# Values first into y's sums, the product with the state after them, between the two halves of W1

## The chip, the cores and the metric

The kernel runs on one core of a Trainium2 chip. The metric is the device time of one execution in microseconds (us). Three runs of the kernel before gave 745.46, 746.64 and 746.76 us; the median is 746.64 us.

## What is computed

The input is X of 2 x 2048 tokens with 128 features. Two branches work on its normalised rows and are added to it: four layers of retention with a feed-forward block, and a mixture of eight experts with top-1 routing. The change lies in the retention layers:

```
for i in range(4):
    x = layer_norm(X) * scale + bias
    Q = rotate(x @ Wq[i]);  K = rotate(x @ Wk[i]);  V = x @ Wv[i]      # 8 heads of 16
    Y = einsum((Q K^T) * Dm, V)         # Dm: decay gamma^(n-m) for n >= m, else 0
    Y = (Y - mean(Y)) / sqrt(var(Y) + eps) * gn_scale + gn_bias
    Yr = (silu(x @ Wg[i]) * Y) @ Wo[i] + X
    X = gelu(layer_norm(Yr) @ W1[i]) @ W2[i] + Yr
```

The decay lets Y be taken in two parts for a piece of 64 tokens: the causal products within the piece times V (here called the values), and Q times a running state of all earlier pieces (the product with the state). Both are sums into the same place.

## The kernel before, in words

All is float32. The 4096 tokens are 8 groups of 512; four layers make 32 items of work, and `run_steps` goes through steps t = -1 to 34. In one step each engine works on items at different stages: item t+1 is projected (q, k, v, gate), item t gets its scores, values and product with the state, item t-1 the variance of its heads and their reciprocal roots, item t-2 Wo, the second layer norm and W1, item t-3 W2. The eight experts run as one block after step 0. Every engine has its own program, written out by hand in a fixed order, with semaphores between them; nothing is scheduled by a tool. PSUM's eight banks are shared out by the table `BANK_USES`; `free(name, t)` waits until the last reader of that bank is done. Banks 3 and 4 hold y alone (`y_bank(a)`, a = 0 and 1 for even and odd pieces of 64 tokens).

The instructions that the change and the prediction speak of:

- `scores` (L492, TensorE): 64 matmul records into s0 to s3. VectorE masks them (`causal_scores`, L769, tile probs) and raises `probs_ready[r]`.
- VectorE then makes `smask` (L769): the state, spread over a 128-row matrix, 1024 elements a row. It waits for the scan of the state (`scanned`) and raises `smask_ready`.
- `transposes("t2", ...)` (L386, tile xhat2; the profile prints it as xhat): four transposes, followed by ScalarE's x2T (L716), the input of W1.
- `earlier(par)` (L501, TensorE): the product with the state, 32 matmuls, 64 records, in array tiles of 128 rows x 32 columns. It opens y's sums (`start=i < 2`) and raises `inter_done`.
- `values(par, pairs)` (L512, TensorE): 64 matmuls in two calls, 128 records, in tiles of 64 x 32; the second call raises `av_done`.
- `w1a`, `w1b` (L391, tile x2T): the two halves of W1, each one float32 matmul of 512 columns, two records, on the whole 128 x 128 array. They raise `w1a_psum` and `w1b_psum`.
- `rt` (L386, tile rstdx), `tq` and `tk` (L386, tile qk), `sums` (L522, tiles of 64 x 32), then in the next step `var` (L551), `wo` and `w2` (L391), `t1` (L386, tile xhat), `scores`.
- ScalarE: after rstdx (L683) it waits for `av_done` and copies and squares y (L727, L728, `y_ready`), then the two Gelus (L733 waits for `w1a_psum`, L735 for `w1b_psum`), the copies of q and k (L739, L740, L743), the half sums of the state (L747, L749), and the next item's xhat (L670), for which `t1` waits.

A float32 matmul shows as two records on PE and two weight loads on PEld. TensorE's order in one step around the change is t2, earlier, values, w1a, w1b, rt, tq, tk, sums.

Of the kernel before, what the change touches and what calls it, by code (L numbers as in the profile page):

```python
# [17 lines left out]
HP = P // 2  # L18
# [60 lines left out]
def retention_moe(nc, x, wqkv, wg, wo, w1, w2, ln, gn, gate, ew1, eb1, ew2, eb2,  # L79
# [21 lines left out]
    with ExitStack() as ctx:  # L101
        def sb(name, shape, dt=F32):
            return ctx.enter_context(nc.sbuf_tensor(name, shape, dt))
# [44 lines left out]
        qT = sb("qT", [P, 2, 3, GT])  # L148
        kT = sb("kT", [P, 2, GT])
        probs = sb("probs", [P, 4, 2 * GT // 2])  # L150
# [34 lines left out]
        def room(at, *shape):  # L185
# [42 lines left out]
            tq_psum, tk_psum, kv_psum, av_done, inter_done = (sem(n) for n in (  # L228
                "t1_psum", "t2_psum", "var_psum", "v_psum", "g_psum", "w1a_psum", "w1b_psum", "rt_psum", "w2_psum",
                "wo_psum", "tq_psum", "tk_psum", "kv_psum", "av_done", "inter_done"))  # L230
# [23 lines left out]
        def place(name):  # L254
            return bank[BANK_USES[PLACE[name]][1]]

        def y_bank(a):
            return bank[3 + a]
# [33 lines left out]
        def layer_of(i):  # L292
            return i // NG
# [16 lines left out]
        def cols(j, n=P):  # L310
            return slice(n * j, n * j + n)
# [72 lines left out]
        def _(pe):  # L384
# [5 lines left out]
            def mm(dst, lhsT, rhs, start=True, stop=True):  # L390
                return pe.matmul(dst, lhsT, rhs, start=start, stop=stop)  # L391
# [80 lines left out]
            def free(name, t):  # L472

                got = last_use(BANK_USES[PLACE[name]][1], PLACE[name], t)
                if got is not None:
                    pe.wait_ge(*got)
# [7 lines left out]
            halves = [slice(0, HP), slice(HP, P)]  # L484
# [12 lines left out]
            def earlier(par):  # L497

                for i in range(SUBS):
                    for r in range(4):  # L500
                        last = pe.matmul(y_bank(i % 2)[cols(r, 32), cols(i // 2, HP)], smask[:, r, :, i],  # L501
                                         qT[:, par, 2, cols(i, HP)], start=i < 2, stop=False,
                                         tile_position=(0, 32 * r), skip_group_check=True)
                return last

            def values(par, pairs):

                for j in range(GC):
                    for m in range(2):
                        for r in pairs:  # L510
                            for a in range(2):
                                last = pe.matmul(y_bank(a)[cols(r, 32), cols(j, HP)],  # L512
                                                 vpad[halves[a], par, j, cols(2 * r + m, 32)],
                                                 probs[halves[a], r, cols(2 * j + m, HP)], start=False, stop=m == 1,
                                                 tile_position=(HP * a, 32 * r), skip_group_check=True)
                return last

# [26 lines left out]
            def step(t, par, n):  # L544
                sp_, sa, sg, sf, sh = stages(t)
                if sg:
                    free("var", t)
                    pe.wait_ge(y_ready, n(-1))
                    for j in range(GC):
                        for q in range(4):  # L550
                            last = pe.matmul(place("var")[cols(q, 32), cols(j, H)], ysq[:, cols(4 * j + q, 32)], blockmean,  # L551
                                             start=True, stop=True, tile_position=(0, 32 * q))
                    last.then_inc(var_psum, 1)
                if sf:
                    free("wo", t)
                    pe.wait_ge(zT_ready, n(-2))
                    for j in range(GC):
                        last = mm(place("wo")[:, cols(j)], zT[:, cols(j)], row(wo_all, layer_of(t - 2)))
                    last.then_inc(wo_psum, 1)
                if sh:  # L560
                    free("w2", t)
                    pe.wait_ge(ha_ready, n(-3))
                    pe.wait_ge(hb_ready, n(-3))
                    wl = row(w2_all, layer_of(t - 3))
                    for j in range(GC):
                        for k in range(2):
                            last = mm(place("w2")[:, cols(j)], hT[:, k, cols(j)], wl[:, :, cols(k)], k == 0, k == 1)
                    last.then_inc(w2_psum, 1)
                if sp_:
                    free("t1", t)  # L570
                    pe.wait_ge(xhat_ready, n(1))
                    transposes("t1", lambda j: xhat[:, j, :], t1_psum)
                if sa:
                    pe.wait_ge(kT_ready, n(0))
                    pe.wait_ge(qb_ready, n(0))
                    for r in range(4):
                        free(f"s{r}", t)
                    for j in range(GC):
                        scores(par, j)
                if sp_:  # L580
                    if t == -1:
                        pe.wait_ge(d_params, PARAMS)
                        pe.wait_ge(v_centred, 1)
                    free("v", t)
                    pe.wait_ge(xT_ready, n(1))
                    for j in range(GC):
                        last = mm(place("v")[:, cols(j)], xT[:, cols(j)],
                                  row(wqkv_all, layer_of(t + 1))[:, :, 2 * P:3 * P])
                    last.then_inc(v_psum, 1)
                    project(t, 0)  # L590
                    project(t, 1)
                    free("g", t)
                    mm(place("g")[:, :], wg_all[:, layer_of(t + 1), :], xT[:, :]).then_inc(g_psum, 1)
                if t == -1:
                    ranks()
                if sp_:
                    project(t, 2)
                    project(t, 3)
                if sg and t == STEPS:
                    spread(t, n)  # L600
                if sf:
                    free("t2", t)
                    pe.wait_ge(x2hat_ready, n(-2))
                    transposes("t2", lambda j: xhat2[:, j, :], t2_psum)
                if sa:
                    need(pe, y_ready, n(-1))
                    pe.wait_ge(smask_ready, n(0))
                    earlier(par).then_inc(inter_done, 1)
                    pe.wait_ge(probs_ready[1], n(0))
                    values(par, (0, 1))  # L610
                    pe.wait_ge(probs_ready[3], n(0))
                    values(par, (2, 3)).then_inc(av_done, 1)
                if sf:
                    free("w1a", t)
                    pe.wait_ge(x2T_ready, n(-2))
                    mm(place("w1a")[:, :], w1_all[:, layer_of(t - 2), 0:P], x2T[:, :]).then_inc(w1a_psum, 1)
                    free("w1b", t)
                    mm(place("w1b")[:, :], w1_all[:, layer_of(t - 2), P:2 * P], x2T[:, :]).then_inc(w1b_psum, 1)
                if sg and t < STEPS:
                    spread(t, n)  # L620
                if sp_:
                    for j in range(GC):
                        pe.wait_ge(qk_ready[j], n(1))
                    free("tq", t)
                    transposes("tq", lambda j: qk[:, j, 0:P], tq_psum)
                    free("tk", t)
                    transposes("tk", lambda j: qk[:, j, P:2 * P], tk_psum)
                    free("kv0", t)
                    pe.wait_ge(v_ready, n(1))
                    sums(1 - par, 0)  # L630
                    free("kv1", t)
                    sums(1 - par, 1).then_inc(kv_psum, 1)
# [5 lines left out]
        def _(act):  # L638
# [51 lines left out]
            def step(t, par, n):  # L690
                sp_, sa, sg, sf, sh = stages(t)
# [26 lines left out]
                if sg and t < STEPS:  # L718
                    expand(n)
                if sa:  # L720
                    act.wait_ge(av_done, n(0))
                    need(act, zT_ready, n(-2))
                    need(act, var_psum, n(-1))
                    for a in range(2):
                        src = y_bank(a)[:, 0:GC * HP].rearrange("p (j n) -> p j n", j=GC)
                        dst = slice(a, 2 * GC, 2)
                        act.copy(ysb[:, par].rearrange("p (j n) -> p j n", n=HP)[:, dst, :], src)  # L727
                        last = act.activation(ysq[:, :].rearrange("p (j n) -> p j n", n=HP)[:, dst, :], src, ACT.Square)  # L728
                    last.then_inc(y_ready, 1)
# [393 lines left out]
```

## Time and profile before

| | us |
|---|---|
| median of 3 runs | 746.64 |
| the profiled execution | 746.91 |
| its span, first to last instruction | 745.1 |
| TensorE busy (matmul) | 647.3 (87%) |
| VectorE busy | 500.5 (67%) |
| POOL busy | 444.7 (60%) |
| ScalarE busy | 388.8 (52%) |

The span is what the trace covers; 1.8 us of the execution lie around it. Busy times are those of the engines' own records; a matmul's end is modelled, so records that follow each other overlap a little, and distances between starts tell more than ends.

### The profile page before, as it was taken

The page shows a single profiled execution, that of the slowest core. Times are in us where ns is not written, and L with a number is a line of the kernel's source. Part 1 is how long each engine was busy: PE and PEld are TensorE (multiplying, and loading weights), DVE is VectorE, ACT ScalarE, POOL GpSimd, SP SyncE. Part 2 cuts the span into 40 slices and gives each one's busy share as a digit, 9 for nine tenths or more (in the row PEclk, how much of TensorE's full clock was granted, in tenths as well). Part 3 has the DMA queues.
Part 4 walks back from the last instruction along what each step waited for, and adds up shares of the span by engine and source line. Part 5 has one row for each costly group of instructions (what it writes and reads, how often), then busy time and mean ns, then how long its engine had stood idle before and what let it go on. Part 6 is the DMA issues. An engine that isn't in the chain of part 4 may idle for free.

```text
span 745.1 us, 32574 instructions
## 1 busy us (share of the span) xinstructions
PE 647.3 (87%) x14028; PEld 516.2 (69%) x14028; DVE 500.5 (67%) x1524; ACT 388.8 (52%) x884; POOL 444.7 (60%) x436
## 2 busy tenths in 40 slices
PE   2856079999889999999999999999999999989764
PEld 1345057787668788777887787777877877877643
DVE  6656011111678888888888888877888888987532
ACT  1524124334366566566765666666766666656421
POOL 4137701101677787777777777777776867776540
PEclk9967579999999999999999999999999999999876
DMA  8921124332000000000000000000000000000000
GB/s 274 369 70 50 46 64 135 89 114 68 20 10 7 7 7 8 7 7 7 11 7 7 7 7 7 7 7 6 11 7 7 8 7 21 22 20 22 24 19 28
DMA packets 26558, 30.23 MB, mean 41 GB/s; under 512 B 2984, under 2 KB 21424, under 8 KB 25904
## 3 DMA queue, kind: packets, MB, share of 16 engines
q1 hardware_dynamic: 23056, 21.32, 9.1%
q0 software_dynamic: 3072, 6.82, 3.0%
q8 instruction: 111, 1.82, 1.0%
q14 instruction: 31, 0.25, 0.1%
q10 hardware_dynamic: 288, 0.01, 0.0%
HBM read 18.70 MB, written 9.45 MB: 38 GB/s over the span
## 4 chain that ended last, share of the span: by engine, by line
PE 63%; issue 5%; POOL 3%; ACT 1%; DVE 1%; DMA 0%; POOLq 0%; DVEq 0%
PE bank L391 34%; PE bank L386 8%; PE bank L512 8%; PE bank L501 5%; PE bank L492 4%; PE bank L522 3%; PE bank L551 2%; POOL rstd L992 2%; POOL rs L992 1%; ACT xhat L670 1%; DVE stats L800 0%; POOL rows_now L1027 0%; ACT x2T L716 0%; DVE res L769 0%; DVE mv L805 0%
## 5 line engine op out<-in xcount | busy, mean ns | idle before, releaser
L992 POOL TENSOR_TENSOR rstd<-vare,power 128x16 f32<-128x16 f32 x64 | 186.7, 2918 | 33.4 <-DVE vare L919 31.1
L670 ACT ACTIVATE xhat<-res,nmr,rs 128x128 f32<-128x128 f32 x256 | 105.3, 490 | 22.8 <-POOL nmr L1005 22.8
L992 POOL TENSOR_TENSOR rs<-ve,power 128x4 f32<-128x4 f32 (+1 forms) x68 | 75.0, 1103 | 65.9 <-DVE ve L809 54.2
L1053 POOL TENSOR_TENSOR qk<-rc,rs_ 128x256 f32<-128x256 f32 x120 | 85.5, 734 | 37.3 <-DVE rs_ L769 37.3
L391 PE MATMUL bank<-wqkv_all,xT 128*128 128x256 f32 (+1 forms) x512 | 101.0, 342 | 1.1 <-ACT xT L695 1.1
L391 PEld LDWEIGHTS bank<-wqkv_all,xT 128*128 128x128 f32 x512 | 76.6, 197 | 26.2 <-issue 19.9
L769 DVE TENSOR_TENSOR probs<-bank,cst 128x512 f32<-128x512 f32 x128 | 79.4, 682 | 7.4 <-PE bank L492 7.2
L512 PE MATMUL bank<-probs,vpad 64*32 64x64 f32 x4096 | 66.0, 221 | 18.5 <-issue 18.5
L512 PEld LDWEIGHTS bank<-probs,vpad 64*32 64x32 f32 x4096 | 58.1, 108 | 23.5 <-issue 21.4
L391 PE MATMUL bank<-x2T,w_all 128*128 128x512 f32 x128 | 67.0, 648 | 1.9 <-ACT x2T L716 1.9
L727 ACT COPY ysb<-bank 128x256 f32<-128x256 f32 x64 | 24.1, 376 | 79.9 <-PE bank L512 79.9
L391 PE MATMUL bank<-w_all,hT 128*128 128x128 f32 x512 | 64.2, 280 | 0.8 <-ACT hT L735 0.8
L391 PEld LDWEIGHTS bank<-w_all,hT 128*128 128x128 f32 x512 | 61.4, 197 | 2.3 <-issue 2.3
L968 DVE SCALAR_TENSOR_TENSOR ysb<-bank,gn_sb,ysb 128x512 f32<-128x512 f32 x32 | 24.0, 751 | 55.1 <-PE bank L386 55.1
L1037 POOL DMA_DIRECT2D slot_y<-e_room x8 | 7.2, 898 | 87.0 <-DVE e_room L769 87.0
L658 ACT ACTIVATE e_hT<-bank,b_sb 128x512 f32<-128x512 f32 x32 | 22.0, 688 | 66.0 <-PE bank L391 63.0
L800 DVE BATCH_NORM_STATS2 stats<-res 128x6 f32<-128x128 f32 x256 | 55.4, 278 | 1.1
L769 DVE TENSOR_TENSOR rc<-bank,ropec 128x256 f32<-128x256 f32 x128 | 53.1, 415 | 2.8 <-POOL qk L1053 2.8
L386 PE MATMUL bank<-cst,xhat 128*128 128x128 f32 x256 | 40.6, 283 | 15.7 <-ACT xhat L670 15.7
L769 DVE TENSOR_TENSOR rs_<-bank,ropes 128x256 f32<-128x256 f32 x128 | 52.8, 412 | 0.0
L1027 POOL DMA_INDIRECT rows_now<-slot_y,slots x32 | 35.8, 1119 | 25.0 <-POOL rows_now L1078 25.0
L1020 POOL DMA_INDIRECT slot_x<-res,slots x32 | 31.9, 997 | 31.0 <-DVE slots L858 21.1
(105 smaller groups left out, 1286.2 us busy)
## 6 DMA issues: line engine op xcount, KB each, us to landing
e_room<-in_ew SPq DMA_DIRECT2D x16, 256.0 KB, 3.2
slot_x<-e_hT SPq DMA_DIRECT2D x8, 320.5 KB, 15.4
e_room<-slot_x SPq DMA_DIRECT2D x8, 320.0 KB
slot_y<-e_room POOLq DMA_DIRECT2D x8, 320.0 KB, 4.2
xin<-in_x SPq DMA_DIRECT2D x4, 512.0 KB, 7.2
ropec<-in_rope_c SPq DMA_DIRECT2D x2, 1024.0 KB, 9.1
ropes<-in_rope_s SPq DMA_DIRECT2D x2, 1024.0 KB, 11.7
out<-xin SPq DMA_DIRECT2D x8, 256.0 KB, 2.3
```

The lines of the kernel that those rows point to most:

```text
L386: mm = pe.transpose(dst, src, ident[0:src.shape[0], 0:src.shape[0]])
L391: return pe.matmul(dst, lhsT, rhs, start=start, stop=stop)
L492: last = pe.matmul(place(f"s{r}")[halves[a], cols(j)], kT[rows, par, c], qT[rows, par, 0:2, c], start=True, stop=True, tile_position=(32 * ...
L501: last = pe.matmul(y_bank(i % 2)[cols(r, 32), cols(i // 2, HP)], smask[:, r, :, i], qT[:, par, 2, cols(i, HP)], start=i < 2, stop=False, t ...
L512: last = pe.matmul(y_bank(a)[cols(r, 32), cols(j, HP)], vpad[halves[a], par, j, cols(2 * r + m, 32)], probs[halves[a], r, cols(2 * j + m, ...
L670: last = act.activation(row(dst, j), row(x, j), ACT.Identity, bias=nmr[:, j:j + 1], scale=rs[:, j:j + 1])
L769: return nc.vector.tensor_tensor(out, a, b, op)
L800: last = nc.vector.bn_stats(st[:, j, :], x[:, j, :])
L992: return nc.gpsimd.tensor_tensor(out, v, power[:, 0:v.shape[1]], ALU.pow)
L1020: nc.gpsimd.indirect_dma_start(out=slot_x, out_offset=bass.IndirectOffsetOnAxis(ap=slots[:, c:c + 1], axis=0), in_=res[:, c, :], in_offset ...
L1027: nc.gpsimd.indirect_dma_start(out=rows, out_offset=None, in_=slot_y, in_offset=bass.IndirectOffsetOnAxis(ap=offsets, axis=0), bounds_chec ...
L1053: nc.gpsimd.tensor_tensor(qk[:, j, :], rc[:, j % 2, :], rs_[:, j % 2, :], ALU.add).then_inc(qk_ready[j], 1)
```

## The change

TensorE issues the values first, and they open y's sums (`start` moves from the product with the state to the first value matmul of each quadrant and bank). Then comes w1a, then the product with the state with its wait for `smask_ready`, then w1b. ScalarE's copy of y waits for `inter_done` in place of `av_done`. Nothing else is changed; the number of instructions is the same.

```diff
@@ earlier
-                                         qT[:, par, 2, cols(i, HP)], start=i < 2, stop=False,
+                                         qT[:, par, 2, cols(i, HP)], start=False, stop=False,
@@ values
-                                                 probs[halves[a], r, cols(2 * j + m, HP)], start=False, stop=m == 1,
+                                                 probs[halves[a], r, cols(2 * j + m, HP)], start=j == 0 and m == 0, stop=False,
@@ TensorE, step
                 if sa:
                     need(pe, y_ready, n(-1))
-                    pe.wait_ge(smask_ready, n(0))
-                    earlier(par).then_inc(inter_done, 1)
                     pe.wait_ge(probs_ready[1], n(0))
                     values(par, (0, 1))
                     pe.wait_ge(probs_ready[3], n(0))
@@
                     pe.wait_ge(x2T_ready, n(-2))
                     mm(place("w1a")[:, :], w1_all[:, layer_of(t - 2), 0:P], x2T[:, :]).then_inc(w1a_psum, 1)
+                if sa:
+                    pe.wait_ge(smask_ready, n(0))
+                    earlier(par).then_inc(inter_done, 1)
+                if sf:
                     free("w1b", t)
                     mm(place("w1b")[:, :], w1_all[:, layer_of(t - 2), P:2 * P], x2T[:, :]).then_inc(w1b_psum, 1)
@@ ScalarE, step
                 if sa:
-                    act.wait_ge(av_done, n(0))
+                    act.wait_ge(inter_done, n(0))
```

TensorE's order in one step of the middle, before. The names are those of the list above; xhat here is xhat2, the input of t2, and w_all is W1.

```order
L386 MATMUL bank<-cst,xhat 128x128 [waits x2hat_ready,v_ready]
L386 MATMUL bank<-cst,xhat 128x128 x3
L501 MATMUL bank<-qT,smask 32x64 [waits smask_ready,y_ready]
L501 MATMUL bank<-qT,smask 32x64 x31
L512 MATMUL bank<-probs,vpad 32x64 [waits probs_ready1]
L512 MATMUL bank<-probs,vpad 32x64 x31
L512 MATMUL bank<-probs,vpad 32x64 [waits probs_ready3]
L512 MATMUL bank<-probs,vpad 32x64 x31
L391 MATMUL bank<-x2T,w_all 128x512 [waits x2T_ready,qkv_read0]
L391 MATMUL bank<-x2T,w_all 128x512 [waits gate_ready]
L386 MATMUL bank<-cst,rstdx 128x128 [waits rstdx_ready,qkv_read3]
```

The same place of TensorE's program in the changed kernel:

```order
L386 MATMUL bank<-cst,xhat 128x128 [waits x2hat_ready,v_ready]
L386 MATMUL bank<-cst,xhat 128x128 x3
L512 MATMUL bank<-probs,vpad 32x64 [waits probs_ready1,y_ready]
L512 MATMUL bank<-probs,vpad 32x64 x31
L512 MATMUL bank<-probs,vpad 32x64 [waits probs_ready3]
L512 MATMUL bank<-probs,vpad 32x64 x31
L391 MATMUL bank<-x2T,w_all 128x512 [waits x2T_ready,qkv_read0]
L501 MATMUL bank<-qT,smask 32x64 [waits smask_ready]
L501 MATMUL bank<-qT,smask 32x64 x31
L391 MATMUL bank<-x2T,w_all 128x512 [waits gate_ready]
L386 MATMUL bank<-cst,rstdx 128x128 [waits rstdx_ready,qkv_read3]
```

The 32 matmuls with the state moved from ahead of the 64 of the values to behind them and behind w1a, and took their wait for smask along; w1b and all that follows stand behind them as before.

## Rows read from the trace of the kernel before

**Rows 1.** The page: busy us, share of the span, instructions of each engine.

```profile
PE 647.3 (87%) x14028; PEld 516.2 (69%) x14028; DVE 500.5 (67%) x1524; ACT 388.8 (52%) x884; POOL 444.7 (60%) x436
```

**Rows 2.** Waits of TensorE: us in total, times, longest.

```profile
PE bank L512 <- issue: 18.5, 17, 1.5
```

**Rows 3.** Timeline of TensorE, a quiet step: start, duration, line, out<-in, records.

```profile
427.71 1.02 PE L391 MATMUL bank<-xT,wg_all 128*128 128x512 f32 x2
428.56 1.03 PE L391 MATMUL bank<-wqkv_all,xT 128*128 128x256 f32 x4
429.43 0.60 PE L386 MATMUL bank<-cst,xhat 128*128 128x128 f32 x4
429.96 1.26 PE L501 MATMUL bank<-qT,smask 128*32 128x64 f32 x64
431.14 1.89 PE L512 MATMUL bank<-probs,vpad 64*32 64x64 f32 x128
432.96 1.99 PE L391 MATMUL bank<-x2T,w_all 128*128 128x512 f32 x4
434.78 0.60 PE L386 MATMUL bank<-cst,rstdx 128*128 128x128 f32 x4
435.22 1.04 PE L386 MATMUL bank<-cst,qk 128*128 128x128 f32 x8
...
440.43 0.60 PE L386 MATMUL bank<-cst,xhat 128*128 128x128 f32 x4
```

**Rows 4.** Timeline of TensorE, two steps that stall in the values.

```profile
446.21 1.26 PE L501 MATMUL bank<-qT,smask 128*32 128x64 f32 x64
...
449.93 0.55 PE L512 MATMUL bank<-probs,vpad 64*32 64x64 f32 x25 [0.99 <-issue]
...
457.46 0.60 PE L386 MATMUL bank<-cst,xhat 128*128 128x128 f32 x4
...
463.24 1.26 PE L501 MATMUL bank<-qT,smask 128*32 128x64 f32 x64
...
466.42 1.11 PE L512 MATMUL bank<-probs,vpad 64*32 64x64 f32 x66 [0.90 <-issue]
```

**Rows 5.** Timeline of TensorE, first and last of the regular steps and further stalls.

```profile
230.63 1.28 PE L501 MATMUL bank<-qT,smask 128*32 128x64 f32 x64
...
416.06 1.12 PE L512 MATMUL bank<-probs,vpad 64*32 64x64 f32 x70 [1.00 <-issue]
...
653.10 0.41 PE L512 MATMUL bank<-probs,vpad 64*32 64x64 f32 x11 [0.92 <-issue]
...
670.10 0.97 PE L512 MATMUL bank<-probs,vpad 64*32 64x64 f32 x52 [1.06 <-issue]
...
700.48 1.94 PE L501 MATMUL bank<-qT,smask 128*32 128x64 f32 x64 [0.33 <-DVE smask L769]
```

**Rows 6.** DMA queues: packets, MB, share; whole span, then 463.9 to 465.0 us.

```profile
q8 instruction: 111, 1.82, 1.0%
...
q8 instruction: 1, 0.02, 5.8%
```

**Rows 7.** Timeline of TensorE in 0.1 us: last record ahead of a change of tile.

```profile
430.99 0.23 PE L501 MATMUL bank<-qT,smask 128*32 128x64 f32 x1
...
432.82 0.22 PE L512 MATMUL bank<-probs,vpad 64*32 64x64 f32 x1
```

**Rows 8.** Timeline of ScalarE and VectorE: idle time before, in brackets.

```profile
428.30 1.22 DVE L769 TENSOR_TENSOR smask<-state,cst 128x1024 f32<-128x1024 f32 x1
...
435.86 0.58 ACT L739 COPY qT<-bank 128x512 f32<-128x512 f32 x1 [0.28 <-PE bank L386]
...
438.04 1.62 ACT L670 ACTIVATE xhat<-res,nmr,rs 128x128 f32<-128x128 f32 x4
...
455.38 1.65 ACT L670 ACTIVATE xhat<-res,nmr,rs 128x128 f32<-128x128 f32 x4
```

**Rows 9.** Timeline of POOL, the drain behind the last scores.

```profile
709.50 5.82 POOL L992 TENSOR_TENSOR rstd<-vare,power 128x16 f32<-128x16 f32 x2 [7.41 <-DVE vare L919]
```

## The prediction, made before the changed kernel ran

> **What bounds the kernel.** I read the page first, then TensorE's waits, then TensorE's timeline step by step, and last the other engines at the places where the change touches them. The span is 745.1 us, and TensorE is busy in 87% of it [rows 1]. From 230.63 to 700.48 us lie 28 regular steps [rows 5], 16.8 us each, and in them TensorE's groups follow one another with hardly a gap: TensorE's order is the path, and what the others do matters only where they come late for it. One wait stands out in it: 17 times, 18.5 us in all, TensorE sits idle in the middle of the values, and the releaser is "issue", no semaphore [rows 2]. A quiet step takes 429.96 to 446.21 = 16.25 us [rows 3, 4]; a step with such a stall takes 446.21 to 463.24 = 17.03 us [rows 4], 0.8 more, since a little time is won back later. 28 quiet steps would be 455.0 us, the trace has 469.85: 14.9 us go with the stalls, of which 15 lie in this stretch and 2 ahead of it.
>
> What the stalls are: the instruction queue moved 111 packets and 1.82 MB, 16.4 KB each [rows 6]. TensorE alone has 2 x 14,028 matmuls and weight loads [rows 1], so an estimate is some 253 instructions, 126 record pairs, to a packet. The place of the stall slides: 25 records are left behind the stall at 449.93, 11 at 653.10, twelve steps later [rows 4, 5], 3.5 records each third step. Another series has 70 left at 416.06 and 52 at 670.10 [rows 5]. That is what a block of fixed length gives against a step that it doesn't divide. And at 463.9 to 465.0, during the 192 records of product and values, one instruction packet moves, and TensorE resumes at 466.42 [rows 4, 6]. So I read: 192 records in 3.0 us (429.96 to 432.96, [rows 3]) use up more than a block faster than the next one arrives, 3.2 to 3.7 us behind the start of the product (466.42 - 463.24, 449.93 - 446.21, [rows 4]).
>
> **The change, part by part.**
>
> Moved: the product (64 records, 1.18 us from 429.96 to 431.14, [rows 3]) goes behind values and w1a. No instruction is added, no DMA moved, and no queue is passed but TensorE's own. Three things follow.
>
> 1. *One more entry into tiles and one more exit.* Entering: t2's four records take 0.53 us up to the product, rt's four take 0.44 up to tq [rows 3]: 0.09. Leaving: the last value record starts at 432.82, w1a at 432.96 [rows 3, 7], 0.14 against 0.01 between value records, and W1's four records take 1.82 us where two of the gate (427.71 to 428.56) take 0.85 [rows 3], so 0.11 more: 0.24. Saved is the change from one tile shape to the other, 430.99 to 431.14 [rows 3, 7], 0.15 against 0.02: 0.13. Net 0.20 a step, in the 30 steps that have both W1 and y: **+5.8 us**. Nothing hides it, TensorE is the path. Bounds: 0.1 (3 us) if the entry behind a long matmul hides in its tail, 0.35 (10.5 us) if both edges cost the full exit. I take the rows' own value. The Trainium skill, "TensorEngine Tiling (Array Packing)", Key Properties, speaks against the change here: a new tiling mode drains the engine. The trace agrees, with the 0.09 and 0.24 us above; without the drain the sum would be 5.8 us lower.
>
> 2. *The stalls.* The packets stay where they are in the count of instructions, but w1a's long matmuls now stand between the dense groups. Count records from the start of the block. In the nine steps of the first series the stall sits at record 153 to 181 (192 less 39 to 11), and the block comes at about 3.6 to 3.9 us. In the new order record 153 is reached at 1.82 (values) + 0.43 + 0.54 (w1a with exit and entry) + 0.1 + 23 x 0.0184 = 3.3 us, record 181 at 3.8 us; before it was 1.18 + 89 x 0.014 = 2.4 and 2.8. About 0.2 us of idle time is left in each where there was 1.0 to 1.5: of 8.4 us lost over quiet steps some 2.2 remain, **-6.2 us**. In the six late stalls of the second series (416.06 to 670.10) the record is 122 to 140. The first two now fall at the end of the values: TensorE is at record 122 after 122 x 0.0142 = 1.7 us, before after 1.18 + 58 x 0.0142 = 2.0, 0.3 us sooner, and the block isn't, +0.6 for both. The third falls inside w1a, -0.4; the last three behind it, 0.8 less each, -2.4. **-2.2 us.** The two stalls ahead of 230 us have no W1 between or lie in the values: +0.2. Sum **-8.2 us**. Bounds: -2 (blocks come 0.5 us later than I read) and -14.9 - 2 (all go). I take the value worked from each place; it is in the middle, as it is worked from distances in two steps.
>
> 3. *y is complete later.* ScalarE's copy of y began right behind the last value record, when w1a begins, which is 0.54 + 0.43 = 0.97 us ahead of w1b (w1a's two records, the first with the exit's share); it now begins when w1b begins. Behind it on ScalarE stand both Gelus, the copies of q and k, the half sums and xhat, for which t1 waits. Of the 1.0 us, 0.28 is idle time of ScalarE ahead of q [rows 8] and goes. The rest is slack of xhat: it ends 457.03 for a t1 at 457.46, 0.43; in the quiet step 439.66 for 440.43, 0.77 [rows 3, 4, 8]. So in a quiet step nothing is left to pay; in one paced like 446 it is up to 0.26. Most steps will be quiet ones: **+0.3 us** (0 to 7). The half sums come later too, and with them VectorE's scan, masks and smask; the masks lie over 1 us ahead of the values, and smask, done at 429.52 for a product at 429.96 [rows 3, 8], is now wanted 2.9 us later. If VectorE's chain grew by more than 1 us, the probs would be the next to come late.
>
> 4. *The wait for smask* is 0.44 us early in the middle steps, so moving it gives nothing there. In the last step TensorE waits 0.33 for it [rows 5]: **-0.3 us**. In the drain POOL's roots start on VectorE's vare, which VectorE does behind zT [rows 9], so a later y is covered there; without that cover the 1 us would show once.
>
> Sum: 5.8 - 8.2 + 0.3 - 0.3 = -2.4 us, on the profiled execution's 746.91 (span 745.1 and 1.8 around it): 744.5. That execution was 0.3 over the median of the runs shown, 746.64, so against the median I say **744.3 us**, 0.3% less.
>
> **The rivals.**
>
> *The stalls stay, only the edges are paid (slower).* If the idle time isn't tied to the density ahead of it, but is a fixed price at each place where a block ends within small matmuls, the 18.5 us remain and 5.8 + 0.3 are added: 752.7. For it: sizes of 0.9 to 1.5 us wherever the place is. Against it: 13 of the 30 steps show none though blocks end in them too, always where slower groups precede. It decides if the resumes come later than 4.3 us behind the start of the values. The Trainium skill, "Runtime: NRT & Kernel Launch", Instruction fetch mechanics, says that the sequencer fetches the next 16 KiB block while it works on the current one, and that the cost is mostly hidden; the packet size agrees with the trace, the 18.5 us do not. By that rule the order could win nothing, and the time would be the one of this rival. Chance 0.15.
>
> *ScalarE becomes the bound (slower).* y late by 1.0 us eats the slack of xhat, and t1 waits 0.25 us in 28 steps: 744.3 + 7 = 751.3. For it: 0.28 + 0.43 is less than 1.0. Against it: 0.28 + 0.77 is not, and removed stalls make steps of that kind. It decides when ScalarE has under 0.7 us of slack. Chance 0.1.
>
> *Gain and price cancel.* Stalls of the first series keep 0.5 us each instead of 0.2 and the entry costs a little more: 746.6, within 0.2%. Chance 0.22.
>
> *All regular stalls go (faster).* If blocks come 0.3 us earlier than I read: 746.6 + 5.8 - 14.9 = about 738 to 741. Chance 0.13.
>
> My forecast, 742.5 to 745.1, has 0.40.
>
> **How the numbers follow.** A measurement of this kernel can tell about 0.2%, 1.5 us, from no change: 745.1 to 748.1 is no change. Faster is forecast and full gain: 0.53; same 0.22; slower 0.25. The range goes from the upper half of the full gain, 740.0, to just short of the two slower rivals, 750.5, which with the low end leaves out about 2 in 10. Both signs hold much of the chance; the forecast's own range is 742.5 to 745.1.
>
> **What would show it.** Right: the idle time "issue" in the values falls from 17 times, 18.5 us, to a few places, and some 0.2 us before L501 or inside it appears in every third step; quiet steps last 16.45 us, 0.2 over 16.25; the first record of L501 starts 0.5 us behind the last of w1a; xhat ends with less than 0.3 us to t1, and TensorE waits for ScalarE's xhat at the ends of the run alone, as before. Wrong: 17 stalls of a microsecond still there at new places, or steps of 16.7 us and more with t1 waiting for xhat.

## The result, and the profile after

The changed kernel takes 738.86 us, the median of 6 runs (737.25 to 740.66). The kernel before, run beside it, has 745.26 us over its 6 runs (742.67 to 746.76); the three shown ahead of the prediction were the slower ones. The ratio is 0.992, 95% interval 0.9895 to 0.9945: the change wins 6 us, 0.8%. A second measurement of the same kernel, further down, gives 0.994 (0.992 to 0.996). The forecast was 744.3 us, 0.3% less than before, with a range down to 740.0. The direction was right; the gain is more than twice the forecast one, and the time lies below the range.

TensorE's waits first: in total, times, longest. Before, one row read 18.5 us in 17 places [rows 2].

```profile
PE bank L512 <- issue: 3.0, 3, 1.2
...
PE bank L501 <- issue: 1.3, 5, 0.4
PE bank L522 <- ACT hT L737: 1.0, 1, 1.0
...
PE bank L551 <- issue: 0.6, 2, 0.3
...
PE bank L391 <- issue: 0.5, 1, 0.5
```

"Issue" has fallen from 18.5 us to 5.4 us, the sum of the four rows. One row is new: `sums` (L522) waited once for the second Gelu (L737, hT). It grows large in two experiments.

Now TensorE's timeline of a step without a stall, the counterpart of [rows 3]: start, duration, line, out<-in, records.

```profile
428.30 1.89 PE L512 MATMUL bank<-probs,vpad 64*32 64x64 f32 x128
430.11 1.12 PE L391 MATMUL bank<-x2T,w_all 128*128 128x512 f32 x2
431.17 1.27 PE L501 MATMUL bank<-qT,smask 128*32 128x64 f32 x64
432.37 1.12 PE L391 MATMUL bank<-x2T,w_all 128*128 128x512 f32 x2
433.33 0.60 PE L386 MATMUL bank<-cst,rstdx 128*128 128x128 f32 x4
433.77 1.04 PE L386 MATMUL bank<-cst,qk 128*128 128x128 f32 x8
434.73 0.92 PE L522 MATMUL bank<-vpad,qk 64*32 64x32 f32 x64
435.58 0.44 PE L551 MATMUL bank<-cst,ysq 128*32 128x8 f32 x32
435.95 1.16 PE L391 MATMUL bank<-wo_all,zT 128*128 128x128 f32 x8
...
438.73 0.60 PE L386 MATMUL bank<-cst,xhat 128*128 128x128 f32 x4
```

From the first value to rt it takes 433.33 - 428.30 = 5.03 us; before it was 434.78 - 429.96 = 4.82 [rows 3]. That is the price of the edges between tile shapes, 0.21 us, where 0.20 was forecast. The product starts 2.87 us behind the block's start.

The largest stall that is left, and a small one in another step:

```profile
460.82 1.87 PE L512 MATMUL bank<-probs,vpad 64*32 64x64 f32 x126
463.91 0.30 PE L512 MATMUL bank<-probs,vpad 64*32 64x64 f32 x2 [1.22 <-issue]
464.14 1.12 PE L391 MATMUL bank<-x2T,w_all 128*128 128x512 f32 x2
```

```profile
396.81 0.78 PE L501 MATMUL bank<-qT,smask 128*32 128x64 f32 x33
397.88 0.74 PE L501 MATMUL bank<-qT,smask 128*32 128x64 f32 x31 [0.28 <-issue]
```

The first is in the same step as 463.24 of before, where the stall came after 192 - 66 = 126 records [rows 4]; it comes after record 126 here too. The matmuls are others now, the count is the same. The second sits behind record 128 + 2 + 33 = 163, in the step that before left 28 of 192, record 164.

The kept traces also show what the stalls wait behind. In before, in each of the 16 steps from 213.02 on that stall, the instruction queue moves one packet 2.2 to 3.0 us ahead of TensorE's resuming, found in windows of 0.1 us; in the step of 463.24 it lies at 463.9, and TensorE resumes at 466.42. Ahead of the three stalls of the change that lie in the values it is 2.2 to 2.4 us.

To see where the rest went I added up, over the 28 regular steps, the distances between the starts of TensorE's groups:

| stretch of the step, sum over 28 steps (us) | before | after | difference |
|---|---|---|---|
| y's block, to rt | 155.2 | 148.4 | -6.8 |
| rt, tq, tk | 39.3 | 39.3 | 0.0 |
| sums | 21.0 | 21.7 | +0.7 |
| var | 12.8 | 13.8 | +1.0 |
| wo, w2 | 82.7 | 82.8 | +0.1 |
| t1 | 9.7 | 9.5 | -0.2 |
| scores up to y's next block, its first wait included | 149.2 | 148.3 | -1.0 |
| all | 469.8 | 463.8 | -6.1 |

The last but one row differs in the last five of the 28 steps alone but for 0.1 us. There before's product waits for smask: it starts 0.14 us behind the end of smask (631.68 + 1.22 = 632.90), and 0.60 us behind the start of t2.

```profile
631.68 1.22 DVE L769 TENSOR_TENSOR smask<-state,cst 128x1024 f32<-128x1024 f32 x1
...
632.44 0.60 PE L386 MATMUL bank<-cst,xhat 128*128 128x128 f32 x4
633.04 1.26 PE L501 MATMUL bank<-qT,smask 128*32 128x64 f32 x64
```

In the change the values start 0.53 us behind it, as in the quiet steps of both:

```profile
626.28 0.60 PE L386 MATMUL bank<-cst,xhat 128*128 128x128 f32 x4
626.81 1.89 PE L512 MATMUL bank<-probs,vpad 64*32 64x64 f32 x128
```

Four such steps and the last one, where it is 1.42 us in before and 0.77 in the change, make 0.9 us.

The first two profiles also differ by 2 us ahead of the first scores, where no instruction was changed; that is spread between runs, and the medians, not the two spans (745.1 and 737.1), say what the change is worth.

### The profile page after: what moved, and what is told of

Its sections match the earlier page's. It is cut to its first block, busy times and chain, and to the rows that moved or that the text cites. A ratio compares the mean times of both kernels' runs of the same rounds, so it can differ in the third digit from the quotient of the medians.

```text
span 737.1 us, 32574 instructions
## 1 busy us (share of the span) xinstructions
PE 650.8 (88%) x14028; PEld 513.7 (70%) x14028; DVE 500.8 (68%) x1524; ACT 380.8 (52%) x884; POOL 448.7 (61%) x436
## 4 chain that ended last, share of the span: by engine, by line
PE 66%; issue 3%; POOL 2%; ACT 2%; DVE 1%; DMA 0%; POOLq 0%; DVEq 0%
PE bank L391 36%; PE bank L386 9%; PE bank L512 7%; PE bank L501 5%; PE bank L492 5%; PE bank L522 3%; PE bank L551 2%; POOL rstd L994 1%; POOL rs L994 1%; POOL qk L1055 0%; ACT xhat L672 0%; DVE stats L802 0%; ACT hT L737 0%; ACT x2T L718 0%; DVE res L771 0%
## 5 line engine op out<-in xcount | busy, mean ns | idle before, releaser
L391 PEld LDWEIGHTS bank<-wqkv_all,xT 128*128 128x128 f32 x512 | 76.6, 196 | 26.0 <-issue 18.5
L391 PE MATMUL bank<-x2T,w_all 128*128 128x512 f32 x128 | 75.2, 673 | 2.4 <-ACT x2T L718 1.9
L512 PE MATMUL bank<-probs,vpad 64*32 64x64 f32 x4096 | 62.6, 220 | 3.0 <-issue 3.0
L512 PEld LDWEIGHTS bank<-probs,vpad 64*32 64x32 f32 x4096 | 56.8, 108 | 9.5 <-issue 9.5
L501 PEld LDWEIGHTS bank<-qT,smask 128*32 128x32 f32 x2048 | 37.7, 152 | 24.9 <-issue 24.7
L1029 POOL DMA_INDIRECT rows_now<-slot_y,slots x32 | 39.4, 1232 | 25.0 <-POOL rows_now L1080 25.0
```

Source lines behind the costliest of these rows:

```text
L512: last = pe.matmul(y_bank(a)[cols(r, 32), cols(j, HP)], vpad[halves[a], par, j, cols(2 * r + m, 32)], probs[halves[a], r, cols(2 * j + m, ...
L1029: nc.gpsimd.indirect_dma_start(out=rows, out_offset=None, in_=slot_y, in_offset=bass.IndirectOffsetOnAxis(ap=offsets, axis=0), bounds_chec ...
```

## The experiments

The theory after the result: a stall sits where a block of TensorE's instructions ends and the next has not come, because the records ahead of it ran too fast; w1a's long matmuls between the dense groups give it the time. The rival: what helped is the new order itself, which takes the wait for smask off the path. Each experiment's time is compared with before's by the ratio of runs on the same chip.

**1. The new order without the split.** From the change:

```diff
                     values(par, (2, 3)).then_inc(av_done, 1)
+                    pe.wait_ge(smask_ready, n(0))
+                    earlier(par).then_inc(inter_done, 1)
                 if sf:
...
-                if sa:
-                    pe.wait_ge(smask_ready, n(0))
-                    earlier(par).then_inc(inter_done, 1)
-                if sf:
                     free("w1b", t)
```

> Values first, then the product with its smask wait, then w1a and w1b together: the new order of y's sums without the split of W1. Theory (w1a's long matmuls between the dense groups give the next instruction block time to arrive): 192 records run on end again, so the 17 stalls of 0.9 to 1.5 us in y's block come back, resumes 3.1 to 4.4 us behind its start, in the product or the values at records 122 to 181; block to rt 4.83 us in quiet steps as before (one entry, one change of shape, one exit); time within 0.4% of before, some 745 to 748. Rival (the gain comes from taking the smask wait off the path, or from opening the sums with the values): as fast as the change, about 739, with few stalls.

Measured: 743.97 us, ratio 0.9969 (0.9948 to 0.999), a little under the expected 745 to 748. The stalls are back, 15 of 17, now mostly in the product. Rows of its TensorE waits:

```profile
PE bank L501 <- issue: 13.5, 14, 1.6
PE bank L512 <- issue: 1.5, 1, 1.5
```

The regular stretch is 467.8 us in place of 469.8. So the order alone gives some 0.3% (0.1 to 0.5), and most of the gain comes from the split. Of the 2.0 us in the stretch 1.2 lie between scores and y's block, 148.1 in place of 149.2: the wait for smask again, as t2's start to y's block sums to 14.9 us in place of 16.0.

**2. The split without the new order.** From before:

```diff
                     earlier(par).then_inc(inter_done, 1)
+                if sf:
+                    free("w1a", t)
+                    pe.wait_ge(x2T_ready, n(-2))
+                    mm(place("w1a")[:, :], ...).then_inc(w1a_psum, 1)
+                if sa:
                     pe.wait_ge(probs_ready[1], n(0))
                     values(par, (0, 1))
```

> The order of before (product first, then values), with w1a moved between them: the split alone. Theory: the dense groups are 64 and 128 records with about 1 us of w1a between. The records at which blocks end (122 to 181 of the y block) are now reached at 3.0 to 3.9 us behind its start, as late as the blocks come, so at the end of the first stalls (records 122 to 129) some 0.2 us are left in place of the 1.2 to 1.5 of the change: idle time 'issue' in y's block under 4 us in all, quiet block 5.04 us as in the change, time 736 to 738, 1 to 3 us under the change. Rival (values first is what helps): no gain over before, about 745, or a smask wait that shows.

Measured: 740.51 us, ratio 0.9929 (0.9904 to 0.9953), not to be told from the change. The mechanism was as expected: idle "issue" in the values is 3.1 us in 8 places, and the step that has the change's worst stall has none:

```profile
461.51 1.26 PE L501 MATMUL bank<-qT,smask 128*32 128x64 f32 x64
462.70 1.13 PE L391 MATMUL bank<-x2T,w_all 128*128 128x512 f32 x2
463.76 1.89 PE L512 MATMUL bank<-probs,vpad 64*32 64x64 f32 x128
465.58 1.12 PE L391 MATMUL bank<-x2T,w_all 128*128 128x512 f32 x2
466.54 0.60 PE L386 MATMUL bank<-cst,rstdx 128*128 128x128 f32 x4
```

The 1 to 3 us under the change did not come: y's blocks sum to 147.1 us, 1.3 less than the change's, but scores to y's block takes 149.4 us, as before, where the change has 148.3, as smask is waited for at the old place. With W1 between them, which group goes first makes no difference that can be measured here.

**3. The grid, shifted by 32 records.** From before, 16 matmuls of the identity at the start, whose product nobody reads:

```diff
             pe.wait_ge(d_const, 16)
+            for _ in range(16):
+                mm(bank[7][:, 0:P], ident, ident)
```

> The kernel before with 16 matmuls of the identity into bank 7 at the start, in TensorE's idle time behind the constants: 64 instructions, 32 record pairs more ahead of everything, their product unused. Theory (the stall sits where an instruction block ends): every stall moves by 32 records towards the start of its step. The series that left 39 to 11 records of the values (25 at 449.93) now leaves 71 to 43 (57 in the step near 446), the series at 84 to 52 vanishes, and a new one that leaves 29 to about 2 appears in the steps that were quiet (429.96: 12). Some 17 stalls again, time within 0.3% of before. Rival (a stall belongs to a step's own contention, for example POOL's gather or a late semaphore): the same places as before.

Measured: the step that was quiet at 429.96 [rows 3], and of the one after it, which left 25 records [rows 4], the values ahead of its stall. The two added lines of source make L503 and L514 of L501 and L512.

```profile
433.46 1.28 PE L503 MATMUL bank<-qT,smask 128*32 128x64 f32 x64
434.67 1.66 PE L514 MATMUL bank<-probs,vpad 64*32 64x64 f32 x113
437.46 0.42 PE L514 MATMUL bank<-probs,vpad 64*32 64x64 f32 x15 [1.14 <-issue]
...
451.85 1.10 PE L514 MATMUL bank<-probs,vpad 64*32 64x64 f32 x72
```

The quiet step stalls at record 64 + 113 = 177. In the next step the stall moved from record 167 to 64 + 72 = 136, and so in every step of the series, by 31 or 32 records: 153 became 122, 181 became 150. The old second series (122 to 140) is gone. The edit touched no semaphore of a step and no gather of POOL; the places follow TensorE's count of instructions. What was wrong is the time: 751.65 us, ratio 1.0089 (1.006 to 1.0119), where 0.3% was the most expected. In this phase 19 places stall and not 17:

```profile
PE bank L514 <- issue: 19.5, 19, 1.3
```

64 instructions in TensorE's idle time cost 0.9%. The profiled spans differ by 3.1 us (748.2 against 745.1), 2.4 of them in the regular stretch; the medians differ by more, 5.7 us, and what makes up the rest no trace shows.

**4 and 5. Without POOL's gathers.** In both kernels the 32 gathers of the experts' rows are left out and rows_now stays zero, so the output lacks the experts' part:

```diff
                     nc.gpsimd.memset(rows_now[:, c % 2, :], 0.0).then_inc(slot_ready, 1)
-                    pool.wait_ge(slot_ready, c + 1)
-                    gather(rows_now[:, c % 2, :], slots[:, c:c + 1], d_gather[c % 2])
...
-                    dve.wait_ge(d_gather[c % 2], 16 * (c // 2 + 1))
+                    dve.wait_ge(slot_ready, c + 1)
```

> The kernel before without POOL's 32 gathers of the experts' rows; rows_now stays zero, so the experts' part is left out of the output. Question: why a quiet step takes 1.47 us from sums to wo where a step with a stall takes 1.06, which makes a stall cost 0.8 net and not 1.2. Theory A (the gather, 1.07 to 1.28 us long, falls onto sums and var in quiet steps): sums to wo is 1.06 in all steps, quiet steps take 15.9 us, the 17 stalls stay; some 4 us faster. Theory B (it is TensorE's own instruction supply after a block end): 1.47 stays in quiet steps, time as before within 0.3%.

> The changed kernel without POOL's 32 gathers; rows_now stays zero, so the experts' part is left out of the output. Beside the kernel before without them (741.2 us, regular stretch 464.75 us). Theory (the gather costs 0.3 to 0.4 us in each step where TensorE reaches sums and var while it runs): sums and var fall to 0.69 + 0.37 in all steps, steps without a stall take 16.05 to 16.1 us, regular stretch 457 to 459 us, time 733 to 735; the change is worth 6 to 7.5 us without the gather too. Rival (the change itself slows sums and var, by its late y): sums and var stay at 0.78 and 0.49 on average, regular stretch over 461.

Measured: before without gathers 741.21 us, ratio 0.9941 (0.992 to 0.9962); the change without them 735.75 us, 0.9866 (0.9837 to 0.9895). Before without gathers, the steps without a stall take 15.85 us where most of them took 16.25 (two late ones 16.2), and sums and var are short in every step. Its TensorE timeline:

```profile
434.57 0.76 PE L522 MATMUL bank<-vpad,qk 64*32 64x32 f32 x64
435.25 0.44 PE L551 MATMUL bank<-cst,ysq 128*32 128x8 f32 x32
435.62 1.16 PE L391 MATMUL bank<-wo_all,zT 128*128 128x128 f32 x8
```

From sums to wo it is 1.05 us. The starts of y's block show what a stall costs then, 15.85 us for the quiet step and 17.15 for the stalled one behind it, 1.3 us more and not 0.8:

```profile
428.33 1.26 PE L501 MATMUL bank<-qT,smask 128*32 128x64 f32 x64
...
444.18 1.27 PE L501 MATMUL bank<-qT,smask 128*32 128x64 f32 x64
...
461.33 1.26 PE L501 MATMUL bank<-qT,smask 128*32 128x64 f32 x64
```

With the gather (before, POOL's row of the quiet step first, then of the stalled one) both sides are slower when they meet:

```profile
436.62 1.28 POOL L1027 DMA_INDIRECT rows_now<-slot_y,slots  x1 [0.78 <-POOL rows_now L1078]
...
452.88 1.07 POOL L1027 DMA_INDIRECT rows_now<-slot_y,slots  x1 [0.78 <-POOL rows_now L1078]
```

At 436.62 the gather falls onto sums (436.19) and takes 1.28 us; at 452.88 it is for the most part over when sums start (453.63) and takes 1.07. Summed over 28 steps sums and var take 33.74 us before and 29.58 without gathers, 35.45 and 30.37 in the change: in these two groups the gathers cost 4.2 and 5.1 us. So the quiet steps of before held 0.4 us of gather that its stalled steps did not, and that is why a stall seemed to cost 0.8. In the change, sums and var grow by 1.7 us over all 28 steps, less than the 0.4 for each vanished stall that I had charged.

It matters where the gather starts against sums. In before and the change, a start 0.42 to 0.67 us behind that of sums adds 0.4 us to sums and var; one 0.22 to 0.28 behind adds under 0.1 in five steps of seven (0.12 and 0.24 in the others) and makes the gather itself 1.43 to 1.50 us long; one 0.46 or more ahead adds 0.1 at most, while two of the change 0.23 and 0.25 ahead add 0.5, all of it in var. A step of the change with the gather at 0.24:

```profile
284.89 0.81 PE L522 MATMUL bank<-vpad,qk 64*32 64x32 f32 x64
...
285.13 1.48 POOL L1029 DMA_INDIRECT rows_now<-slot_y,slots  x1 [0.79 <-POOL rows_now L1080]
```

For the change without gathers I had 457 to 459 us of regular stretch, 733 to 735 in all and a worth of 6 to 7.5 us. It is 460.4 and 735.75, with leftovers of 0.4 to 0.7 us at more places than in the change, and the change's worth without gathers is 4.4 us by the stretches, 0.75% by the two ratios, close to the 0.8% with them: the gain doesn't hang on the gathers.

**6. y later still.** In the change ScalarE waits for w1b too before it copies y:

```diff
                     act.wait_ge(inter_done, n(0))
+                    if sf:
+                        act.wait_ge(w1b_psum, n(-2))
```

> The changed kernel, in which ScalarE waits for w1b_psum too before it copies y, so that the copy starts about 1 us later still; TensorE's order is untouched. Theory (in the changed kernel a late y is covered, with 0.3 us of cover left in quiet steps): the next us shows in part, t1 waits for xhat 0.5 to 0.8 us a step, 14 to 22 us slower than the change, 753 to 761. Rival (ScalarE has much more slack than its xhat shows, y late costs nothing): 739, same as the change.

Measured: 763.09 us, ratio 1.0255 (1.023 to 1.028), some 24 us slower than the change, a little over the expected 14 to 22. The place is another in the main. Its TensorE waits:

```profile
PE bank L522 <- ACT hT L739: 19.7, 29, 2.0
PE bank L386 <- ACT xhat L672: 16.2, 7, 4.2
```

Not t1 but the second half of `sums` waits most, 29 times: it writes to bank 5, which the second Gelu must have read, and the Gelus stand behind y's copy on ScalarE. In the timeline sums break in the middle:

```profile
443.55 0.46 PE L522 MATMUL bank<-vpad,qk 64*32 64x32 f32 x32
444.63 0.46 PE L522 MATMUL bank<-vpad,qk 64*32 64x32 f32 x32 [0.63 <-ACT hT L739]
```

`t1` comes second: in all 28 steps it starts 0.14 to 0.15 us behind the end of xhat, where the change has 0.27 and more in all but the last, and from wo to scores the steps take 97.4 us in place of 92.3. So the cover for a late y that gives out first was not the one I had named. In the change's quiet step the second Gelu ends at 434.70 for a second half of sums at about 435.1, and xhat at 438.27 for a t1 at 438.73:

```profile
434.05 0.65 ACT L737 ACTIVATE hT<-bank 128x512 f32<-128x512 f32 x1
...
436.56 1.71 ACT L672 ACTIVATE xhat<-res,nmr,rs 128x128 f32<-128x128 f32 x4
```

That leaves about 0.4 us on the one and 0.46 on the other, of which 0.15 is what t1 keeps even when it waits. By these rows a delay of y that is half a microsecond longer should already show in every step; only delays of about 1 us were run.

**7. Both halves of W1 between.** From the change, w1b moved ahead of the product too:

```diff
+                    free("w1b", t)
+                    mm(place("w1b")[:, :], ...).then_inc(w1b_psum, 1)
                 if sa:
                     pe.wait_ge(smask_ready, n(0))
                     earlier(par).then_inc(inter_done, 1)
```

> The changed kernel with w1b ahead of the product as well: values, w1a, w1b, product. TensorE reaches records 153 to 181 of the y block 0.9 us later. Theory for the stalls: the leftovers of 0.4 to 0.6 us in steps 4, 10, 13, 25 and 28 go, those at records 115 to 126 of the values (steps 8, 14, 17, some 1 to 1.5 us) stay, the one at 129 shrinks to under 0.3; idle 'issue' in the block about 4 us. Price: y is complete 0.95 us later, and t1 waits for xhat 0.5 us or more a step, so 745 to 752 in all. If ScalarE's slack is larger than xhat shows, 736 to 737.

Measured: 754.66 us, ratio 1.0145 (1.0111 to 1.0178). Both halves of the theory show at once: y's blocks are the shortest of all, 141.0 us over 28 steps (median 4.93), with stalls left at records 122, 126 and 129 alone. And the Gelu's wait eats it:

```profile
PE bank L522 <- ACT hT L736: 15.0, 29, 1.9
...
PE bank L512 <- issue: 2.1, 2, 1.2
```

The time was a little over the expected 745 to 752, and the long wait was at sums again; t1 stands 0.14 to 0.15 us behind xhat here too in all steps but one, with 97.3 us from wo to scores.

**8. The change with its grid shifted by 20 records.**

```diff
             pe.wait_ge(d_const, 16)
+            for _ in range(10):
+                mm(bank[7][:, 0:P], ident, ident)
```

> The changed kernel with 10 matmuls of the identity at the start, TensorE idle there, their product unused: 20 record pairs more ahead of everything. Theory: every block end moves 20 records towards the start of its step. Records 115, 122, 126, 129 (0.7 to 1.5 us each) become 95 to 109, where nothing stalled; 133 to 140 become 113 to 120, up to one stall of 1 us; 153 to 181 become 133 to 161, 0 to 0.3 each; a third series appears at 175 to 209, 0.3 to 0.6 each where under 190. Idle 'issue' 3 to 4 us in place of 5.4, time 736 to 738. Rival (the grid doesn't set the leftovers): as the change, stalls at the same records.

Measured: 735.11 us, the fastest of all complete kernels and a little under the expected 736 to 738, ratio 0.9878 (0.9857 to 0.9899). Idle "issue" is 2.2 us, where 3 to 4 were expected; the stalls at 115 to 129 are gone, and one of 1.0 us is left, where 133 to 140 had moved to:

```profile
606.54 1.74 PE L514 MATMUL bank<-probs,vpad 64*32 64x64 f32 x117
609.30 0.41 PE L514 MATMUL bank<-probs,vpad 64*32 64x64 f32 x11 [1.01 <-issue]
```

The regular stretch is 460.0 us against 463.8. It and the change were not timed side by side. Against before, its interval and that of the change's first measurement overlap from 0.9895 to 0.9899; that of the change's second one (experiment 10) begins at 0.992, clear of it.

**9 and 10. The grid held in place, and the change once more.** A doubled matmul in two steps of three keeps the block ends from drifting:

```diff
+            for _ in range(2):
+                mm(bank[7][:, 0:P], ident, ident)
...
-                    for r in range(4):
+                    for r in [0, 1, 2, 3] + [3] * (again and j == GC - 1):
...
-                    sums(1 - par, 0)
+                    sums(1 - par, 0, again=t % 3 != 0)
```

> The changed kernel with the ends of the instruction blocks held in place: two matmuls of the identity at the start, and in two steps of three the last matmul of the first sums is issued twice (the same product into the same place, 4 instructions, about 0.02 us), so that three steps come out at about ten blocks. Theory: the block ends no longer drift 3.5 records every three steps; they stand near records 100, 142 and 185 of the y block in all regular steps, where the changed kernel showed stalls of 0 to 0.2 us. Idle 'issue' in y's block under 1.5 us after step 2, the regular stretch 455 to 458 us (463.8 in the change), time 730 to 733. Rival (stalls are not set by the grid): as the change.

> The changed kernel once more, unaltered, on the same chip as e9_locked, so that the two are compared with the same runs of before: ratio 0.989 to 0.995 to before, stalls at the same records of the y block (115 to 129, and 153 to 181) as in its first profile, since the block ends are fixed by the program; which of the leftovers show may differ by some 0.5 us each.

Measured on the same chip: 738.43 us, ratio 0.9915 (0.9882 to 0.9947), and the change 739.77 us, 0.994 (0.992 to 0.996). The stalls do stand still, at records 140 to 143 and 181 to 183, but they are not as small there as I had read from single steps. Its waits:

```profile
PE bank L514 <- issue: 2.0, 2, 1.3
...
PE bank L503 <- issue: 1.9, 6, 0.3
```

The two in L514 lie in the first two steps behind the experts. The regular stretch is 461.1 us, not 455 to 458, the time not the expected 730 to 733, and it can't be told from the change's. The change itself repeats: stalls at records 122, 126, 129 and 160 to 177 again, but none at 115, which stood in the first profile.

## Why the prediction was right in direction and wrong in size

*What bounds the kernel, and what the stalls are*: right. Experiment 3 moves them by the 31 to 32 records that were put ahead, experiment 9 holds them in place, and experiment 1 brings them back. That each is a wait for the next block of instructions is read from the size of the packets and from the packet that moves 2.2 to 3.0 us ahead of each resuming; no experiment changed the packets themselves. The Trainium skill ("Runtime: NRT & Kernel Launch", Instruction fetch mechanics) says that fetching is mostly hidden; in this kernel it is not where 192 records run on end: 18.5 us before, 5.4 after. The 256 instructions to a block that it names agree with the 253 estimated from the packets.

*Point 1, the edges*: right. 4.82 to 5.03 us in a quiet block, +0.21 where 0.20 was forecast. Over 30 steps 0.20 is 6.0 us and not the 5.8 of the sum, a slip without weight; and the steps without a stall are 13 of the 28 regular ones, not of 30.

*Point 2, the stalls*: the step that failed, by its size. I forecast -8.2 us. Of the 148.4 us that y's blocks take in the change, 28 x 5.04 = 141.1 are work, so 7.3 us of stall time are left; before it was 155.2 - 28 x 4.83 = 20.0 (4.83 and 5.04 are the medians of the quiet blocks). The stalls lost 12.7 us in the blocks. The places and the leftovers were near: the first series was to keep 2.2 us and kept 2.8; of the second, those at 122 and 126 stayed, changed by -0.1 and +0.3 us, 129 kept 0.7, 133 to 140 vanished, and one at 115 was new, 1.0 us. What I mis-sized is the worth of a stall that goes. I took the net difference between a stalled and a quiet step of before, 0.8 us, though the block's own rows gave 1.0 to 1.8; the rest I took as lost again in every step. Only 1.7 us were, in sums and var over 28 steps, so the term measured -11.0. Experiments 4 and 5 say what the rest is: the gather on POOL, which met sums in the quiet steps of before. In the change's steps without a stall it starts in part only 0.2 to 0.4 us behind sums, where it costs little (16.1 to 16.2 us a step), and in part 0.5 to 0.6 (16.5 us). Why it starts nearer in some steps than in others stays open.

*Point 3, y later*: the price was small, as forecast: one wait of 1.0 us, in the first step behind the experts, where 0.3 stood. What I named as next late, xhat for t1, comes only second. Experiments 6 and 7 show the second Gelu late for bank 5 and the second half of sums, 29 times. I had listed who stands behind y's copy on ScalarE, but followed only the last of them and not each to the bank that it frees.

*Point 4, smask*: too small. I had 0.3 us in the last step and nothing in the others, as I had read the lead of smask in the middle steps alone. It is 0.65 in the last step and 0.07 in each of the four ahead of it, 0.9 in all. The traces agree: from t2's start to y's block it is 16.0 us over 28 steps with the product first (before, and experiments 2 and 4) and 14.9 to 15.3 with the values first (experiments 1, 5 and 10, and the change). Experiment 5 still has 149.3 us from scores to y's block, since its projections between scores and t2 are 0.9 us longer than in experiment 4, in the late steps; why is open.

*The sum*, for the regular stretch: 28 x 0.21 = +5.9, stalls -12.7, sums and var +1.7, the rest, smask above all, -1.0, gives -6.1, and the trace has -6.1, the medians -6.4. Of the 5.4 us between 744.3 and 738.86, 1.4 are before's own median, 746.64 by three runs and 745.26 by six; 2.8 are point 2 (11.0 against 8.2) and 0.6 point 4. The last 0.6 lie in differences too small to be told apart.

*The rivals*: that the stalls stay is refuted by the 5.4 us. That ScalarE becomes the bound did not happen, but it is real 1 us further on. The full gain of 738 to 741 us was nearest; I gave it 0.13, and what it says, that all regular stalls go, is not what happened: 7.3 us of them are left.

## What to carry to other kernels

Where an engine is idle for "issue" in the middle of a run of small instructions, look at whether the place slides by a fixed count from step to step: then long instructions among the short ones can help (here the split alone gave 0.7%, the order of the short ones alone 0.3%). A stall's worth is what its own group loses; what other groups win back in the stalled steps is another term, with another cause, to be looked up by itself. A lead has to be read in the late steps too, not in those of the middle alone. And whoever delays a group must follow every instruction behind it on the waiting engine to the buffer that it frees.

## What the runs showed of the hardware that was not expected

Small changes in the number of TensorE's instructions, without any work on the path, move this kernel's time by -0.5% to +0.9%: 64 instructions put ahead of before gave a ratio of 1.0089, 40 put ahead of the change gave 0.9878 where the change has 0.992 and 0.994. A change that shifts instructions has to be judged against this spread of places. And an indirect gather that POOL issues slows TensorE's small matmuls that run meanwhile: sums take 0.92 to 0.98 us in place of 0.76 and the gather up to 1.58 in place of 1.07, though the two share no data; without the gathers all sums are short. A shift of 0.2 us between the two starts makes the difference between 0.4 us and almost nothing (experiments 4 and 5). By what path they meet was not tried.
